# Residual statistics between the second and third part of the softmax normalisation

### Which function is being tuned?

```python
h = tok(x, itok)                                  # embedding, layer norm, gate
h = h + L0_attn(layernorm(h))                     # 12 heads of 64, relative positions on keys and values
h = h + L0_ffn(layernorm(h))                      # mixture of 8 experts, top 2
...
# inside L0_attn
attn = softmax(q @ k.T * scale + q @ rel_k * scale)
out  = attn @ v + attn @ rel_v
return out @ wproj + bproj
```

### What was edited?

`normalise` takes the parts it is to do as arguments. In a turn it is called for parts 0 and 1, then come the residual's statistics, then part 2.

```diff
-                def normalise():
-                    for i in range(3):
+                def normalise(*parts):
+                    for i in parts:
                         v.wait_ge(S["exp_done"], 1)
                         v.sem_inc(S["exp_done"], -1)
                         own(v.reciprocal(rinv[:, 4 * i:4 * i + 4], psum_[:, 4 * i:4 * i + 4]))
...
                     maxima()
                     if n > 0:
                         add_proj(b - 1)
+                    normalise(0, 1)
+                    if n > 0:
                         norm_statistics(v, self.ln, T, h[:, bass.ds((b - 1) * D, D)])
-                    normalise()
+                    normalise(2)
                     if n > 0:
                         tail_norm(b - 1, (j - 1) % RING, times if times is not None else (b - 1) // RING)
```

### Where does the old version spend its time?

One profiled execution on the slowest core, in us unless ns is written; L12 is line 12 of the kernel. 1 busy time (PEld: TensorE's weight loads), 2 busy tenths in 40 slices (PEclk: granted clock), 3 DMA queues, 4 the chain that ended last, 5 costly groups with the idle time before them and its releaser, 6 DMA issues. The chain is left out here.

```text
span 3255.5 us, 98561 instructions
## 1 busy us (share of the span) xinstructions
PE 3078.8 (95%) x35044; PEld 2433.9 (75%) x35045; DVE 1993.1 (61%) x6148; ACT 1525.5 (47%) x4954; POOL 1052.9 (32%) x1515
## 2 busy tenths in 40 slices
PE   2999999999999999968999999979999999979998
PEld 2888888888888888847899999956666666646667
DVE  2677677776677777653444444438888888853332
ACT  1444444444444444422333333337777888742222
POOL 1223333333333333322000000046777888820000
PEclk9999999999999999978999999969999999989999
DMA  6000000000000000022111111100111000000000
GB/s 136 9 9 19 19 18 19 19 17 19 17 19 19 18 18 19 18 93 61 41 41 42 41 42 41 41 22 22 45 48 33 21 19 20 20 4 19 18 22 19
DMA packets 85956, 96.54 MB, mean 30 GB/s; under 512 B 22114, under 2 KB 77156, under 8 KB 85336
## 3 DMA queue, kind: packets, MB, share of 16 engines
q1 hardware_dynamic: 67240, 55.42, 6.2%
q0 software_dynamic: 18352, 36.22, 3.9%
HBM read 57.47 MB, written 33.82 MB: 28 GB/s over the span
## 5 line engine op out<-in xcount | busy, mean ns | idle before, releaser
L1247 ACT ACTIVATE hT<-bank,wb 128x128 f32<-128x128 f32 x816 | 225.8, 375 | 431.4 <-ACTq L1243 431.4
L1357 PE MATMUL bank<-shared,hT 128*128 x1632 | 301.8, 335 | 0.0
L1630 DVE TENSOR_REDUCE nm<-bank 128x3 f32<-128x384 f32 x512 | 260.4, 550 | 65.8 <-PE bank L1784 65.2
L1449 POOL DMA_INDIRECT shared<-yslots,yrows x64 | 70.2, 1097 | 660.4 <-POOLq L1154 640.4
L106 POOL TENSOR_TENSOR ln_ve<-ln_mv,consts 128x1 f32<-128x1 f32 x192 | 36.1, 188 | 742.2 <-POOLq L105 742.2
L1357 PEld LDWEIGHTS bank<-shared,hT 128*128 128x128 f32 x1632 | 261.7, 190 | 16.7 <-issue 0.5
L503 ACT ACTIVATE shared<-bank,nmax 128x128 f32<-128x128 f32 x768 | 269.4, 398 | 2.8 <-ACTq L500 2.3
L1504 ACT ACTIVATE ex<-bank 128x384 f32<-128x384 f32 x512 | 222.0, 485 | 87.5 <-PE bank L1796 85.9
L1796 PE MATMUL bank<-shared,kp 32*128 32x384 f32 x1024 | 241.0, 546 | 3.4 <-ACT ex L1504 3.0
L1340 PE MATMUL bank<-zT,wb 128*128 128x128 f32 x1632 | 211.3, 280 | 3.4
L1340 PEld LDWEIGHTS bank<-zT,wb 128*128 128x128 f32 x1632 | 194.4, 193 | 17.6 <-issue 17.5
(11 more groups left out here) (341 smaller groups left out, 7417.2 us busy)
## 6 DMA issues: line engine op xcount, KB each, us to landing
zt<-zslots SPq DMA_DIRECT2D x136, 96.0 KB, 1.9
yslots<-yt SPq DMA_DIRECT2D x136, 96.0 KB, 1.6
out<-ob SPq DMA_DIRECT2D x16, 366.0 KB
shared<-in_moe_w SPq DMA_DIRECT2D x1, 4608.0 KB, 14.9
moe_w<-in_a SPq DMA_DIRECT2D x5, 582.0 KB
shared<-in_a SPq DMA_DIRECT2D x5, 576.0 KB
moe_w<-in_moe_w SPq DMA_DIRECT2D x2, 1152.0 KB
zslots<-zrow,slot_ids POOLq DMA_INDIRECT x128, 2.4
```

The lines of the kernel that those rows point to most:

```text
L1247: last = act.activation(hT[p][:, P * m:P * m + P], ps[2 * p + i][:, P * k:P * k + P], ACT.Gelu_apprx_tanh, bias=wb[p][:, F + HF + m:F + HF ...
L1357: last = pe.matmul(ps[4 + p][:, 0:D], hT[p][:, P * m:P * m + P], w2[:, bass.ds(e * (MT * D) + m * D, D)], start=(m == 0), stop=(m == MT - 1))
L1630: v.tensor_reduce(out=nm[x % 2][:, at:at + 3], in_=ps[i][:, 0:N3].rearrange("p (n j) -> p n j", j=P), op=ALU.max, axis=AX, negate=True).th ...
```

### How fast was the old version?

| | before |
|---|---|
| time, median of 3 runs | 3266.56 us (3263.74 to 3269.59) |
| time of the profiled execution | 3257.34 us |
| its span | 3255.5 us |
| TensorE (PE) busy | 3078.8 us, 95% |
| VectorE (DVE) busy | 1993.1 us, 61% |
| ScalarE (ACT) busy | 1525.5 us, 47% |
| GpSimd (POOL) busy | 1052.9 us, 32% |
| mean granted TensorE clock | 0.975 |

### What was expected?

TensorE was taken to bound the first stage, with VectorE's 0.37 us a turn vanishing in its wait for the output projection. The sum on the path was zero, giving 3267 us, range 3261 to 3274 us.

### Did it help?

The kernel needs nearly the same time, 0.49% more.

The kernel became slower: median 3276.97 us of 12 runs (3269.37 to 3284.94) against 3263.11 us of 12 runs of the kernel before (3253.85 to 3269.59). The ratio is 1.0049, its 95% interval 1.0037 to 1.0060. It is estimated from all the runs; the two medians alone differ by 13.9 us, or 0.42%.

What follows compares the result with a forecast made beforehand.

Steps and rivals of the forecast that it cites:

- What bounds the stage: First stage: TensorE sets the pace, with two waits of together 0.3 us; reordering VectorE can only make it wait.
- The third multiply stays where it was: Normalisation's third part: same instructions ahead in either order, multiply still ends near 655.54, transposes start at 655.81 as before.
- VectorE gains 0.37 us of lateness: Ahead of the residual's layer norm: GpSimd's 1.24 us inverse root, covered by only 0.87 us, idles VectorE 0.37 us a turn.
- The lateness vanishes in the wait for the projection: Ahead of VectorE's sum: its 0.50 us wait for the output projection absorbs the 0.37 us, leaving 0.13 us; no adding up.
- The slower case: Third multiply over 0.27 us later, as by late maxima: 0.2 us in each of 64 turns, 13 us, 3279.5 us; chance 0.14.

### Why was the prediction wrong?

The kernel was forecast to stay at 3267 us and took 3276.97 us. The main cause of the 0.49% is that VectorE became 0.77 us late in nearly every turn, because the statistics' new place leaves too little work between them and the layer norm to cover GpSimd's inverse root. In two turns of every four the maxima then come too late, the exponentials and the third part of the normalisation with them, and TensorE, which had no room, waits: 11.7 us in 32 waits, where it had 0.3 us in 2. With other work moved into VectorE's wait, so that it was only 0.18 us late, and the statistics still in their new place, the kernel took as long as before (ratio 0.9999). With the old order and VectorE made 0.76 us late by a useless addition of 192 columns, it lost the same 0.49%. Times in a turn are counted below from the start of its output projection, and come from one turn of each trace; a time such as 622.45 is read from the trace of the changed kernel, unless another is named.

**What bounds the stage: right.** TensorE has no waits to give back, and the change could only add some. It held: of the stage's 17.5 us, 14.4 us are idle time of TensorE (0.5 us before, 14.8 us after), and no engine's busy time in the whole kernel changed by over 7 us. The other 3.2 us stand in the trace as longer busy time of the same matmuls.

**The third multiply stays where it was: right when VectorE is in time.** The same instructions stand ahead of it in either order. With the lateness cut to 0.18 us it ended 6.49 us after the projection's start, against 6.38 us before, and the transposes started at 6.66 us in both. The 0.10 us are the wait ahead of the first reciprocal, which now stands right behind the sum with the projection (0.35 us idle; the statistics stood there with 0.24 us). The slack behind the multiply was over-sized, though: the prediction let it end 0.27 us later. When the transposes wait for it they start 0.14 us behind its end (622.45 behind 622.31), so of the time between 6.38 us and 6.66 us some 0.14 us are slack.

**VectorE gains 0.37 us of lateness: mis-sized, this is the step that failed.** The round trip to GpSimd was taken from the embedding's statistics, 1.24 us, and 0.87 us of reciprocal and multiply set against it. The trace after shows 0.58 us idle and 0.77 us of lateness. The round trip was taken too short by 0.31 us: from the end of the residual's statistics (621.33) to its layer norm (622.88) it takes 1.55 us, because the power on GpSimd, the inverse root's last step, took 0.85 us, and the embedding's 0.54 us. Both stand in the trace of the kernel before, the residual's first:

```profile
653.25 0.85 POOL L109 TENSOR_TENSOR ln_rstd<-ln_ve,consts 128x1 f32<-128x1 f32 x1 [0.18 <-POOLq L108]
...
657.57 0.54 POOL L109 TENSOR_TENSOR ln_rstd<-ln_ve,consts 128x1 f32<-128x1 f32 x1 [0.18 <-POOLq L385]
```

The cover was 0.98 us and not 0.87 us, from 621.33 to the multiply's end (622.31), and that leaves 1.55 - 0.98 = 0.57 us. Two more terms were missing. Before the change the layer norm started 0.08 us ahead of the multiply's end, and this is lost too; and the whole normalisation comes 0.10 us later, by the wait ahead of the first reciprocal. 0.58 + 0.08 + 0.10 = 0.76 us.

**The lateness vanishes in the wait for the projection: wrong place to look for the room.** The prediction held 0.37 us against the 0.50 us that VectorE waited ahead of its sum with the projection, in the turn with the least room that it had read (another turn had 0.39 us). But the maxima stand ahead of that wait, and the exponentials hang on the maxima. Their room is another. In the kernel of the old order with the useless addition, a third reciprocal that had to wait for ScalarE started 4.45 us after the first exponential (617.03 - 612.58), and the transposes 1.17 us behind it (618.20 - 617.03). It must start by 6.66 - 1.17 = 5.49 us for them not to be late. So the first exponential may slip from 0.57 us to about 1.04 us, and the maxima, 0.81 us ahead of it when it waits for them, from -0.35 us to about +0.2 us in this turn. In the new order there is less: the statistics stand ahead of the third reciprocal, which starts 4.63 us after the first exponential (621.29 - 616.66), so the first exponential must start by about 0.86 us and the maxima by about +0.05 us. With 0.77 us of lateness the maxima came at +0.38 us, and the first exponential at 1.19 us. In the turn with the 0.50 us the maxima stood 0.12 us ahead of the projection, so their room in the new order was under 0.2 us:

```profile
713.06 1.89 DVE L664 TENSOR_REDUCE nmax<-bank 128x4 f32<-128x512 f32 x3 [0.26 <-PE bank L975]
```

How much passes the room can be counted over the 62 turns of the kernel before. Put 0.77 us later, the maxima pass +0.05 us in 34 turns, by 13.4 us together; the changed kernel had 32 waits of 11.7 us. Put 0.37 us later they pass it in 12 turns, by 2.1 us together. So by this estimate 0.37 us would have stayed in the predicted range, though not at nothing. The nearest run is the old order with VectorE 0.27 us late, which cost nothing that is clear of the noise (ratio 1.0005). The waits for the projection did shrink, from 60 to 29: in half of the turns the lateness used them up too.

**The slower case** was named with its way, late maxima that delay the exponentials, and its size, 3279.5 us, near the measured 3276.97 us; it was given a chance of 0.14. That the size was near is luck: it was put together as 0.2 us in each of 64 turns, and the trace shows 32 waits of 0.37 us on average. What it lacked was the sum that would have made it the likeliest case: 0.77 us against 0.4 us of room in the turn shown. The route ends lower than thought, though: in the late turns the second reciprocal waits too (0.26 us), and in the new order the statistics stand behind it, which makes the 4.63 us out of 4.45 us. Whether these 0.18 us a late turn show in the time was not settled. At equal lateness the profiled stage took 6.3 us more in the new order, and the count over the turns gives as much (13.4 us past +0.05 us, 7.4 us past +0.23 us); the timed ratios did not differ at all. Of TensorE's idle time after the change, 2.0 us are three gaps in the middle of groups of matmuls in which the trace shows no semaphore; their cause is open.

### What carries over to other kernels?

A result of another engine needs enough work between its request and its use; when a request is moved towards its use, add up the whole round trip of that very instance, not of a similar one, and compare ends with starts as the trace has them. Room is to be read at every hand-over that lies behind the delay, in order, not at the first large wait: here a wait of 0.50 us for TensorE stood behind the hand-over to ScalarE, which in the same turn had under 0.2 us. Where the pacing engine has no idle time, a delay within the room is free, and what goes past the room is lost in each turn that is short of it: here in two of four.

### What did the runs show of the hardware?

The same GpSimd instruction (L109, a power on 128x1) took 0.54 us when VectorE was idle behind the embedding's statistics, and 0.85 us behind the residual's, where it starts while VectorE's 512-column multiply is under way (621.88 against 621.62 to 622.31). In one turn of the kernel in which the moved sum filled part of the wait, an issue gap of 0.32 us delayed the multiply, so that the power started first; its timeline:

```profile
656.00 0.18 DVE L677 RECIPROCAL rinv<-psum_ 128x4 f32<-128x4 f32 x1 [0.32 <-issue]
656.23 0.56 POOL L109 TENSOR_TENSOR ln_rstd<-ln_ve,consts 128x1 f32<-128x1 f32 x1 [0.18 <-POOLq L108]
656.32 0.69 DVE L679 TENSOR_TENSOR shared<-shared,rinv 128x512 f32<-128x512 f32 x1
...
657.20 0.37 DVE L94 TENSOR_SCALAR zrow<-h,ln_mv,ln_rstd 128x192 f32<-128x192 f32 x1
```

There it took 0.56 us, the layer norm had no wait, and the multiply took its usual 0.69 us, 0.32 us behind its reciprocal's start as always. Which of the two starts first decides on 0.3 us of GpSimd's time. The same happened in two turns each of the kernels before and after (0.56 us, with the multiply 0.09 to 0.11 us behind). In a third turn of the kernel before the two started within 0.01 us of each other (355.89); there the power took 0.56 us and the multiply 0.72 us in place of 0.69 us.

The Trainium skill, page "SBUF — State Buffer", section "SBUF: two separate sides", says that a GpSimd instruction that reads SBUF and a VectorE instruction with two SBUF inputs contend for a shared pair of ports, which whichever starts first holds for its whole instruction while the other blocks. For GpSimd as the second the trace agrees in direction, 0.85 us against 0.54 us; the power ended 0.42 us behind the multiply (622.73 against 622.31), a little sooner than a full block and then 0.54 us would put it. For VectorE as the second it doesn't agree: the multiply started 0.09 us after the start of a power of 0.56 us and was not held up, and here the measurement decides. Recorded spans of GpSimd are rough, and where in its 0.56 us the power reads SBUF is not shown.
